# A vision transformer on one core: a second PSUM bank for a group of heads, a piece of the norm on GpSimd, and a new order of stages

## The chip, the cores and the metric

The kernel runs on one NeuronCore of a Trainium2 chip. The metric is the device time of one execution in microseconds (us), the median of the runs. Engines: PE is TensorE (PEld its weight loads), DVE is VectorE, ACT is ScalarE, POOL is GpSimd, SP issues the transfers.

## The reference

A two-layer vision transformer on 64 images of 3 x 224 x 224, all in float32:

```python
h = tokens(x)                       # 14 x 14 patches of 16 x 16 + class token + position: (64, 197, 192)
h = h + attn0(layernorm(h))         # one head of width 192
h = h + moe_ffn(layernorm(h))       # one of 3 experts per image, chosen by the mean token; 192 -> 768 -> 192
h = h + attn1(layernorm(h))         # 12 heads of width 16, then a projection
h = h + ffn1(layernorm(h))          # 191 patch tokens: 192 -> 768 -> 192; 6 class tokens: routed pairs of weights
```

## The kernel before, in words

Two images are in flight: `p = 0` (a, the first) and `p = 1` (b, the second), each with its own tiles and its own four PSUM banks `b[0]` to `b[3]` (2 KB a partition each). A token row is split into T = 2 tiles of 99 partitions. 32 pairs of images are worked through; one turn of the loop (28 turns in the loop, four written out) does every stage once for both images.

A stage is a name in `FLOW`. Each engine runs through the same list of stages in the same order and does its own part of each; semaphores tie the parts together. `MERGE` says how the list of a and that of b are interleaved: each letter "a" or "b" takes the next stage of that image, "r" puts one of seven regroup copies (GpSimd) there; b's list begins at stage `B_FIRST`. Stages in `AHEAD` belong to the next pair of images. So an engine never goes past a stage whose input is missing, even if a later stage is ready.

The stages that matter here:

- `x0`, `x1`: TensorE turns the regrouped pixels of both images in six tiles; VectorE and ScalarE copy them to `xT` (L1006, L1228). `x1`'s tiles reuse the banks of `x0`'s.
- `tok0`, `tok1`: patch embedding. `q0 v0 s0 p0 o0`: first layer's attention. `route`: TensorE forms the routing logits in bank 3, VectorE follows with seven short instructions. `load`: SP fetches the chosen expert's weights.
- `stat1` to `stat4`: VectorE takes mean and variance, GpSimd makes `rstd` (an add, L607, and a power, L609). `norm1` to `norm4`: VectorE writes the normalised tokens `xn`, 192 wide, and 64 of the columns a second time behind them, four `tensor_scalar` in all (L996). `turn1` to `turn4`: TensorE transposes `xn` (L688), ScalarE takes the high part, VectorE the low part (L1021); after `turn2` VectorE also sums the tokens (`xsum`), and `turn2` uses bank 3.
- `qk1_0`, `qk1_1`, `v1`: second layer's queries, keys, values. VectorE makes the low parts (L1080), SP puts high and low parts by three transfers each into `q_stack` and `k_stack`.
- `max0` to `max5`, `maxT`: row maxima of the scores. `att0` to `att11`: scores of one head on TensorE (banks 0 and 1 in turn, L836), exponential on ScalarE into a ring of six (L1272). At `att5`, `att9` and `att13` TensorE also multiplies four heads' probabilities by the values (L849, into bank 2) and VectorE reads that bank three times:

```python
v.stream_shuffle(sums1[p][:], b[2][:, 0:SP_], ...)                        # L1098
v.reciprocal(inv1[p][:], sums1[p][:])                                     # L1100
v.tensor_tensor(headT[p][:, gr, :], b[2][:, 0:SP_], inv1[p][:], ALU.mult) # L1102 -> heads_ready
```

The second and third group wait for `heads_ready` of the one before (L844). `proj` waits for the third (L853, matmuls at L663).
- `hid0`, `out0`, `hid1`, `out1`: the two feed-forward layers.

Many matmuls are recorded by the helper at L663; they are told apart by their tiles.

Of the kernel before, what the change touches and what calls it, by code (L numbers as in the profile page):

```python
# [17 lines left out]
ALU = mybir.AluOpType  # L18
# [6 lines left out]
D = 192  # L25
# [3 lines left out]
T = 2  # L29
SP_ = R * T  # L30
# [38 lines left out]
B_FIRST = 31  # L69
MERGE = ("baaaraaarbbbrbbabbabbababaraaabbbbbababbaabbaabbbraabaababbbaaabaaaababaaaababab"  # L70
         "araaabbbrababaabbaabbaabababbaaabbababbbbbb")
# [33 lines left out]
TOK_BANK = 2  # L105
TURN_BANK = {1: 0, 2: 3, 3: 1, 4: 0}
# [3 lines left out]
def vit_kernel(nc, x, tok_w, tok_b, cls_tok, pos, attn_w, wg, w1, b1, w2, b2, w_qkv, w_proj, b_proj,  # L110
               fc1_w, fc1_b, fc2_w, fc2_b, gate_pair, atom_in_w, atom_in_b, atom_out_w, atom_out_b,
               balance, out, scratch):
    with ExitStack() as ctx:
# [6 lines left out]
        def both(name):  # L120
            return [sem(f"{name}_{p}") for p in range(2)]
# [152 lines left out]
        xn_ready, xn_turned, xnT_ready = both("xn_ready"), both("xn_turned"), both("xnT_ready")  # L274
        xn_high, g_high = both("xn_high"), both("g_high")
# [72 lines left out]
        def head(n):  # L348

            return (n % 2) * HALF + n // 2  # L350
# [221 lines left out]
        def _(pool):  # L572
# [37 lines left out]

            run_stages(pool, stages)
# [4 lines left out]
        def _(pe):  # L616
# [97 lines left out]
            def stages(name, p, it):  # L714
# [59 lines left out]
                elif name == "route":  # L774
                    pe.wait_ge(xsum_ready[p], it + 1)
                    accumulate(b[3][0:R, ROUTED:ROUTED + EXPERTS],
# [50 lines left out]
                elif name[0] == "att":  # L827
# [11 lines left out]
                    if s % 4 == 1 and s > 4:  # L839

                        gr = s // 4 - 1
                        pe.wait_ge(p1_ready[p], HEADS * it + 4 * gr + 4)
                        if gr:
                            pe.wait_ge(heads_ready[p], GROUPS * it + gr)  # L844
                        for kt in range(T):
                            rows = R if kt == 0 else R - 1
                            for h in range(4 * gr, 4 * gr + 4):
                                r = (h % 4) * 32
                                last = t_.matmul(b[2][r:r + 32, 0:SP_], vals[p][0:rows, kt, head(h), :], ring(p, h)[0:rows, kt, :],  # L849
                                                 start=(kt == 0), stop=(kt == T - 1))  # L850
                        last.then_inc(heads_done[p], 1)
# [56 lines left out]
        def _(dve):  # L908
# [81 lines left out]
            def apply_norm(p, it, n):  # L990
# [3 lines left out]
                for t in range(T):  # L994
                    for at, lo in ((0, 0), (D, 128)):
                        last = v.tensor_scalar(xn[p][:, t, at:at + D - lo], norm_source(p, n)[:, t, lo:D],  # L996
                                               moments[p][:, t, 0:1], rstd[p][:, t:t + 1], ALU.subtract, ALU.mult)
                last.then_inc(xn_ready[p], 1)

            def stages(name, p, it):  # L1000
# [93 lines left out]
                elif name[0] == "att" and name[1] % 4 == 1 and name[1] > 4:  # L1094
# [3 lines left out]
                    v.stream_shuffle(sums1[p][:], b[2][:, 0:SP_], [HD + i % HD for i in range(2 * HD)]).then_inc(sums1_ready[p], 1)  # L1098
# [3 lines left out]
                    v.tensor_tensor(headT[p][:, gr, :], b[2][:, 0:SP_], inv1[p][:], ALU.mult).then_inc(heads_ready[p], 1)  # L1102
# [218 lines left out]
```

## Time and profile before

| | |
|---|---|
| median of 3 runs | 3085.68 us (3084.01 to 3088.59) |
| profiled execution | 3087.1 us, span 3085.3 us |
| mean granted TensorE clock | 0.949 |
| busy: PE, PEld | 2781.4 us (90%), 2576.9 us (84%) |
| busy: DVE, ACT, POOL | 2025.1 us (66%), 1407.5 us (46%), 358.4 us (12%) |
| DMA | 238.85 MB, mean 77 GB/s |

The span is the time from the first to the last instruction of that execution; the small rest lies around it. Busy times count the engine's own instructions, not its waits. A granted clock of 1.00 is 2.4 GHz, one of 0.50 is 1.2 GHz.

### The profile page before, as it was taken

Reading aid. Unit: us, or ns where it says so; the run is one execution under the profiler, and the core shown is the slowest. Engines: PE = TensorE matmul, PEld = TensorE weight load, DVE = VectorE, ACT = ScalarE, POOL = GpSimd, SP = SyncE. Lnnn points to the kernel's source line nnn. Section 1 sums busy time; section 2 is a strip of 40 time slices with the busy share of each in tenths; the row PEclk is TensorE's granted clock in tenths of the full one; section 3 lists DMA queues with packets and bytes.
Section 4 is the critical chain, followed back from the end, with each engine's and each line's share of the span. In section 5 each row is a group of like instructions: output and inputs, shape, how many; then the busy total and the mean of one; then the engine's idle time right before and its main releaser. Section 6 shows DMA issues by size and latency. Waiting matters only on the chain.

```text
span 3085.3 us, 63497 instructions
## 1 busy us (share of the span) xinstructions
PE 2781.4 (90%) x23190; PEld 2576.9 (84%) x23190; DVE 2025.1 (66%) x5096; ACT 1407.5 (46%) x2902; POOL 358.4 (12%) x746
## 2 busy tenths in 40 slices
PE   6699999999999999999999999999999999998868
PEld 4588988898888888888988888889888988888756
DVE  4466676667666766676677667766766676677434
ACT  2245444454454445445544454454444444544421
POOL 0111011111111111111111111111111111110000
PEclk9799999999999999999999999999999999999868
DMA  4322222122222212222222222222222222222130
GB/s 119 105 66 79 90 88 66 63 90 88 67 78 90 78 58 81 90 65 81 86 88 67 66 86 88 67 78 90 88 63 66 90 87 67 78 75 67 59 82 19
DMA packets 101374, 238.85 MB, mean 77 GB/s; under 512 B 24950, under 2 KB 78471, under 8 KB 90316
## 3 DMA queue, kind: packets, MB, share of 16 engines
q1 hardware_dynamic: 101324, 238.18, 25.2%
q8 instruction: 32, 0.52, 0.1%
q14 instruction: 18, 0.15, 0.0%
HBM read 164.70 MB, written 13.82 MB: 58 GB/s over the span
## 4 chain that ended last, share of the span: by engine, by line
PE 70%; DVE 21%; issue 4%; ACT 3%; POOL 1%; SPq 1%; DMA 1%; DVEq 0%; ACTq 0%; POOLq 0%
PE banks L663 42%; PE banks L708 16%; DVE inv L1100 7%; PE banks L818 4%; DVE hx L996 4%; DVE sums L1098 2%; DVE stats L982 2%; PE banks L688 2%; PE banks L836 2%; ACT xT L1228 1%; PE banks L849 1%; DVE hx L1073 1%; PE banks L763 1%; DVE headT L1102 1%; DVE xnT L1021 1%
## 5 line engine op out<-in xcount | busy, mean ns | idle before, releaser
L1089 DVE TENSOR_REDUCE nmax<-banks 99x4 f32<-99x788 f32 x384 | 360.1, 973 | 79.4 <-PE banks L818 78.0
L607 POOL TENSOR_TENSOR var_eps<-moments,eps 99x2 f32<-99x2 f32 x256 | 50.3, 196 | 2561.0 <-DVE moments L987 2561.0
L1272 ACT ACTIVATE probs_rest<-banks 99x396 f32<-99x396 f32 x512 | 231.7, 499 | 240.9 <-PE banks L836 233.5
L849 PE MATMUL banks<-probs_rest,vals 99*32 99x198 f32 (+1 forms) x2048 | 182.5, 373 | 120.8 <-DVE headT L1102 117.9
L663 PE MATMUL banks<-tok_wT,xT 128*99 128x192 f32 x1536 | 274.6, 330 | 10.4 <-ACT xT L1228 10.4
L836 PE MATMUL banks<-q_stack,shared 128*99 128x198 f32 x1536 | 253.5, 280 | 27.3 <-ACT probs_first L1272 27.1
L1100 DVE RECIPROCAL inv<-sums 128x198 f32<-128x198 f32 x192 | 267.2, 1392 | 6.6
L708 PE MATMUL banks<-fc_wT,hidT 128*99 128x192 f32 x1536 | 270.4, 326 | 0.0
L708 PE MATMUL banks<-w_sb,hidT 128*99 128x192 f32 x1536 | 268.1, 326 | 0.0
L663 PEld LDWEIGHTS banks<-tok_wT,xT 128*99 128x99 f32 x1536 | 243.5, 167 | 16.0 <-DVE xT L1006 15.4
L836 PEld LDWEIGHTS banks<-q_stack,shared 128*99 128x99 f32 x1536 | 184.9, 172 | 78.9 <-ACT probs_first L1272 38.8
L708 PEld LDWEIGHTS banks<-w_sb,hidT 128*99 128x99 f32 x1536 | 243.2, 166 | 0.0
L708 PEld LDWEIGHTS banks<-fc_wT,hidT 128*99 128x99 f32 x1536 | 240.7, 166 | 0.0
L663 PE MATMUL banks<-tokT,fc_wT 128*128 128x198 f32 x1920 | 233.4, 281 | 1.2 <-DVE tokT L1021 1.2
L1255 ACT ACTIVATE hidT<-banks,fc_bc 128x198 f32<-128x198 f32 x384 | 142.6, 423 | 195.0 <-PE banks L663 195.0
L663 PEld LDWEIGHTS banks<-tokT,fc_wT 128*128 128x128 f32 x1920 | 228.1, 198 | 1.5 <-DVE tokT L1021 1.5
L663 PE MATMUL banks<-xnT,shared 128*128 128x198 f32 x1920 | 228.6, 276 | 0.0
L663 PEld LDWEIGHTS banks<-xnT,shared 128*128 128x128 f32 x1920 | 221.1, 193 | 0.0
L818 PE MATMUL banks<-shared,q_stack 127*99 127x198 f32 x1536 | 205.3, 273 | 11.2 <-DVE nmax L1089 5.3
L849 PEld LDWEIGHTS banks<-probs_rest,vals 99*32 99x32 f32 (+1 forms) x2048 | 81.0, 118 | 159.2 <-DVE headT L1102 127.5
L663 PE MATMUL banks<-proj_wT,headT 128*99 128x192 f32 x768 | 163.2, 360 | 38.3 <-DVE headT L1102 37.5
L818 PEld LDWEIGHTS banks<-shared,q_stack 127*99 127x99 f32 x1536 | 171.4, 169 | 13.9 <-DVE nmax L1089 7.1
(189 smaller groups left out, 5240.8 us busy)
## 6 DMA issues: line engine op xcount, KB each, us to landing
shared<-w_split SPq DMA_DIRECT2D x64, 1152.0 KB
xin<-in_x_dram SPq DMA_DIRECT2D x32, 1176.0 KB
w_sb<-in_L_ffn_W_dram SPq DMA_DIRECT2D x64, 576.0 KB, 5.7
q_stack<-hi SPq DMA_DIRECT2D x128, 148.5 KB, 2.5
shared<-hi SPq DMA_DIRECT2D x128, 148.5 KB, 2.5
q_stack<-low SPq DMA_DIRECT2D x64, 148.5 KB, 2.3
shared<-low SPq DMA_DIRECT2D x64, 148.5 KB, 2.5
out_dram<-hx SPq DMA_DIRECT2D x64, 73.5 KB
```

What stands on the lines that cost most here:

```text
L663: last = t_.matmul(dst, a, b, start=(j == 0), stop=(j == len(pairs) - 1))
L688: last = t_.transpose(b[:, k * SP_ + t * R:k * SP_ + (t + 1) * R], xn[p][:, t, k * 128:(k + 1) * 128], ident[0:R, 0:R])
L708: t_.matmul(b[0:R, t * D:(t + 1) * D], hidT[p][:, c, t * R:(t + 1) * R], w[:, c, :], start=(c == 0), stop=False)
L818: last = t_.matmul(b[n % 4][0:R, t * SP_:(t + 1) * SP_], q_stack[p][0:MAX_ROW, n, t * R:(t + 1) * R], k_stack[p][0:MAX_ROW, n, :], start=T ...
L836: last = t_.matmul(b[s % 2][0:R, kt * SP_:(kt + 1) * SP_], k_stack[p][:, s, kt * R:(kt + 1) * R], q_stack[p][:, s, :], start=True, stop=True)
L849: last = t_.matmul(b[2][r:r + 32, 0:SP_], vals[p][0:rows, kt, head(h), :], ring(p, h)[0:rows, kt, :], start=(kt == 0), stop=(kt == T - 1))
L982: last = v.bn_stats(stats[p][:, t, :], norm_source(p, n)[:, t, :])
L996: last = v.tensor_scalar(xn[p][:, t, at:at + D - lo], norm_source(p, n)[:, t, lo:D], moments[p][:, t, 0:1], rstd[p][:, t:t + 1], ALU.subtr ...
L1089: v.tensor_reduce(nmax1[p][:, :, 2 * j:2 * j + 2].rearrange("p t h -> p h t"), src, AX, ALU.max, negate=True).then_inc(nmax1_ready[p], 1)
L1100: v.reciprocal(inv1[p][:], sums1[p][:]).then_inc(inv1_ready[p], 1)
L1255: last = s_.activation(hidT[p][:, c, :], b[HIDDEN_BANK[layer][j]][:, (c % 2) * SP_:(c % 2 + 1) * SP_], ACT.Gelu, bias=bias[:, c:c + 1], sc ...
L1272: s_.activation(ring(p, s).rearrange("p k s -> p (k s)"), b[s % 2][0:R, 0:T * SP_], ACT.Exp).then_inc(p1_ready[p], 1)
```

## The change

Three things. The second group of heads (`att9`) goes to bank 3 instead of bank 2; the third group then waits only for the first to be read, the second waits until `turn2`'s sum has left bank 3, and `route` waits until the second group has been read. Of norm's four instructions, the second copy of the 64 columns of the first tile is written by GpSimd, and the transposes wait for it as well. `FLOW` and `MERGE` are new: among others `o0`, `stat2`, `norm2` and `turn2` come before most of the `att` stages, `x1` directly behind `x0`, `qk1_1` ahead of `v1`. The merged list of one turn becomes (a: first image, b: second; letters R are regroups, a minus marks a stage of the previous turn's pair):

```
a:hid0_0 a:hid0_1 a:hid0_2 b:att2- a:R0 b:att3- a:out0_0 b:turn2- a:out0_1 a:stat3 b:att4- b:att5- b:att6-
a:norm3 b:att7- b:att8- b:att9- b:att10- b:att11- a:turn3 b:att12- b:att13- a:stat1 b:route- a:norm1 a:qk1_0
a:qk1_1 a:v1 b:proj- a:turn1 b:stat4- b:norm4- b:tok0- b:load- a:q0 a:v0 b:turn4- b:tok1- a:max0 a:max1
b:hid1_0- b:hid1_1- b:hid1_2- a:max2 a:max3 a:R1 b:out1_0- a:max4 a:max5 b:out1_1- a:maxT a:s0 b:hid0_0 b:hid0_1
a:p0 a:R2 b:hid0_2 a:o0 a:stat2 a:att0 b:out0_0 a:norm2 a:att1 b:out0_1 a:R3 a:att2 b:stat3 a:R4 a:att3 a:turn2
a:att4 a:att5 a:R5 a:att6 a:att7 b:norm3 a:att8 a:att9 a:att10 a:att11 a:att12 b:turn3 a:att13 b:stat1 a:route
b:norm1 b:qk1_0 b:qk1_1 a:proj a:R6 b:v1 a:x0 b:turn1 a:x1 a:stat4 b:q0 b:v0 a:norm4 a:tok0 b:max0 a:load
a:turn4 b:max1 a:tok1 b:max2 a:hid1_0 b:max3 b:max4 a:hid1_1 b:max5 a:hid1_2 b:maxT b:s0 a:out1_0 b:p0 a:out1_1
b:o0 b:stat2 b:att0 b:norm2 b:att1
```

Before, it was, from the same stage to the second image's `att3`:

```
a:hid0_0 a:hid0_1 a:hid0_2 a:R0 a:out0_0 a:out0_1 a:stat3 a:R1 b:att4- b:att5- b:att6- a:R2 b:att7- b:att8-
a:norm3 b:att9- b:att10- a:turn3 b:att11- b:att12- a:stat1 b:turn2- a:norm1 b:att13- a:qk1_0 a:R3 a:v1 a:qk1_1
a:turn1 b:route- b:proj- b:stat4- a:q0 b:norm4- a:v0 b:tok0- b:load- a:max0 a:max1 b:turn4- b:tok1- a:max2 a:max3
b:hid1_0- b:hid1_1- b:hid1_2- a:R4 a:max4 a:max5 b:out1_0- a:maxT a:s0 b:out1_1- a:p0 b:hid0_0 b:hid0_1 b:hid0_2
a:att0 a:att1 a:o0 b:out0_0 a:att2 a:att3 a:stat2 a:norm2 b:out0_1 a:att4 b:stat3 a:att5 a:att6 a:att7 a:att8
b:norm3 a:att9 b:turn3 a:att10 b:stat1 a:att11 a:R5 a:att12 a:turn2 a:att13 b:norm1 b:qk1_0 b:v1 a:R6 a:route
b:qk1_1 a:proj b:turn1 a:x0 a:stat4 b:q0 b:v0 a:x1 a:norm4 b:max0 b:max1 a:tok0 a:load b:max2 a:turn4 b:max3
a:tok1 b:max4 b:max5 a:hid1_0 a:hid1_1 a:hid1_2 b:maxT b:s0 a:out1_0 b:p0 a:out1_1 b:att0 b:att1 b:o0 b:att2 b:att3
```

The diff, cut to its core:

```diff
-FLOW = ("""hid0_0 hid0_1 hid0_2 out0_0 out0_1 stat3 norm3 turn3 stat1 norm1 qk1_0 v1 qk1_1 turn1 q0 v0 max0
-        max1 max2 max3 max4 max5 maxT s0 p0 att0 att1 o0 att2 att3 stat2 norm2 att4 att5 att6 att7 att8 att9
-        att10 att11 att12 turn2 att13 route proj x0 stat4 x1 norm4 tok0 load turn4 tok1 hid1_0 hid1_1 hid1_2
-        out1_0 out1_1""")
+FLOW = ("""hid0_0 hid0_1 hid0_2 out0_0 out0_1 stat3 norm3 turn3 stat1 norm1 qk1_0 qk1_1 v1 turn1 q0 v0 max0
+        max1 max2 max3 max4 max5 maxT s0 p0 o0 stat2 att0 norm2 att1 att2 att3 turn2 att4 att5 att6 att7
+        att8 att9 att10 att11 att12 att13 route proj x0 x1 stat4 norm4 tok0 load turn4 tok1 hid1_0 hid1_1
+        hid1_2 out1_0 out1_1""")
...
+HEADS_BANK = [2, 3, 2]
...
+                if name[:4] == "norm":
+                    n = int(name[4])
+                    pool.wait_ge(rstd_ready[p], norm_count(n, it))
+                    if not (n == 1 and isinstance(it, int) and it == 0):
+                        pool.wait_ge(xn_turned[p], norm_count(n, it) - 1)
+                    pool.nop(nofuse=True)
+                    g.tensor_scalar(xn[p][:, 0, D:DD], norm_source(p, n)[:, 0, 128:D], moments[p][:, 0, 0:1],
+                                    rstd[p][:, 0:1], ALU.subtract, ALU.mult).then_inc(xn_tail[p], 1)
...
             def turn_tokens(p, it, n, b):
                 pe.wait_ge(xn_ready[p], norm_count(n, it))
+                pe.wait_ge(xn_tail[p], norm_count(n, it))
...
                 elif name == "route":
                     pe.wait_ge(xsum_ready[p], it + 1)
+                    if not isinstance(it, int) or it:
+                        pe.wait_ge(heads_ready[p], GROUPS * it - 1)
...
-                        if gr:
-                            pe.wait_ge(heads_ready[p], GROUPS * it + gr)
+                        if gr == 1 and not (isinstance(it, int) and it == PAIRS - 1):
+                            pe.wait_ge(xsum_ready[p], it + 2)
+                        if gr == 2:
+                            pe.wait_ge(heads_ready[p], GROUPS * it + 1)
...
-                                last = t_.matmul(b[2][r:r + 32, 0:SP_], ...
+                                last = t_.matmul(b[HEADS_BANK[gr]][r:r + 32, 0:SP_], ...
...
-                for t in range(T):
-                    for at, lo in ((0, 0), (D, 128)):
+                for t, at, lo in ((0, 0, 0), (1, 0, 0), (1, D, 128)):
```

VectorE's shuffle and product read `b[HEADS_BANK[gr]]` accordingly.

## Rows read from the trace of the kernel before

**Rows 1.** Waits of TensorE: engine, line, for whom; us in total, times, longest.
```profile
PE banks L849 <- DVE headT L1102: 117.9, 109, 2.0
```

**Rows 2.** Busy us in stretches (times from the span's start); PEclk is the granted clock.
```profile
1509.82:1598.51 88.69, 82.58 (x710) 77.20 (x709) 60.94 (x156) 43.18 (x89) 11.02 (x23) 0.96 0.25 78
1598.51:1687.17 88.66, 81.57 (x710) 76.31 (x709) 60.35 (x155) 43.07 (x89) 11.03 (x23) 0.98 0.24 75
1587.49:1594.32 6.83, 6.66 (x46) 5.47 (x47) 6.53 (x16) 2.28 (x5) 2.01 (x4) 0.50 0.00 0
1642.10:1645.51 3.41, 3.41 (x11) 3.14 (x12) 2.33 (x10) 0.39 (x2) 0.00 (x0) 0.50 0.41 117
1636.93:1639.94 3.01, 2.98 (x34) 2.80 (x30) 2.66 (x11) 0.99 (x2) 1.45 (x3) 1.00 0.00 0
1553.35:1559.40 6.05, 6.05 (x47) 6.05 (x47) 5.31 (x20) 1.38 (x4) 1.45 (x3) 1.00 0.35 101
1643.37:1644.58 1.21, 1.21 (x5) 1.11 (x5) 1.06 (x8) 0.39 (x2) 0.00 (x0) 0.50 0.52 152
```

**Rows 3.** Timeline of TensorE, second image's heads: start, us, what; [idle before <-releaser].
```profile
1628.53 0.54 PE L836 MATMUL banks<-q_stack,shared 128*99 128x198 f32 x4
...
1630.82 0.82 PE L836 MATMUL banks<-q_stack,shared 128*99 128x198 f32 x4 [0.41 <-ACT probs_first L1272]
1632.81 0.36 PE L849 MATMUL banks<-probs_rest,vals 99*32 99x198 f32 x2 [1.16 <-DVE headT L1102]
...
1633.62 0.43 PE L836 MATMUL banks<-q_stack,shared 128*99 128x198 f32 x2
...
1636.12 0.88 PE L849 MATMUL banks<-probs_rest,vals 99*32 99x198 f32 x16 [1.21 <-DVE headT L1102]
...
1642.07 2.24 PE L663 MATMUL banks<-proj_wT,headT 128*99 128x192 f32 x6 [1.21 <-DVE headT L1102]
```

**Rows 4.** Timeline of TensorE, first image's heads, of two periods.
```profile
1582.44 0.54 PE L836 MATMUL banks<-q_stack,shared 128*99 128x198 f32 x4
...
1672.82 0.54 PE L836 MATMUL banks<-q_stack,shared 128*99 128x198 f32 x4
...
1675.11 0.82 PE L836 MATMUL banks<-q_stack,shared 128*99 128x198 f32 x4 [0.41 <-ACT probs_first L1272]
1676.89 0.36 PE L849 MATMUL banks<-probs_rest,vals 99*32 99x198 f32 x2 [0.96 <-DVE headT L1102]
...
1680.21 0.88 PE L849 MATMUL banks<-probs_rest,vals 99*32 99x198 f32 x16 [1.00 <-DVE headT L1102]
```

**Rows 5.** Timeline of VectorE, second image's heads, and a norm2 further on.
```profile
1629.57 0.62 DVE L982 BATCH_NORM_STATS2 stats<-hx 99x6 f32<-99x192 f32 x2
...
1630.55 0.38 DVE L1098 STREAM_SHUFFLE sums<-banks 128x198 f32<-128x198 f32 x1
...
1632.67 1.11 DVE L996 TENSOR_SCALAR hx<-hx,moments,rstd 99x192 f32<-99x192 f32 x4
...
1638.60 1.29 DVE L996 TENSOR_SCALAR hx<-tok_out,moments,rstd 99x192 f32<-99x192 f32 x4 [0.25 <-POOL rstd L609]
...
1641.94 1.03 DVE L1080 SCALAR_TENSOR_TENSOR low<-hi,banks 96x396 fp32r<-96x396 f32 x2
...
1671.40 1.11 DVE L996 TENSOR_SCALAR hx<-h_tok,moments,rstd 99x192 f32<-99x192 f32 x4 [1.08 <-POOL rstd L609]
```

**Rows 6.** Timeline of ScalarE, second image's heads.
```profile
1630.27 0.89 ACT L1272 ACTIVATE probs_first<-banks 99x396 f32<-99x396 f32 x2 [0.46 <-PE banks L836]
```

**Rows 7.** Timeline of GpSimd there.
```profile
1637.78 0.69 POOL L609 TENSOR_TENSOR rstd<-var_eps,minus_half 99x2 f32<-99x2 f32 x1
1638.43 0.61 POOL L595 COPY xg<-xin 84x512 f32<-84x512 f32 x1
```

**Rows 8.** DMA issues of the page: KB each, median us to landing.
```profile
w_sb<-in_L_ffn_W_dram SPq DMA_DIRECT2D x64, 576.0 KB, 5.7
q_stack<-hi SPq DMA_DIRECT2D x128, 148.5 KB, 2.5
```

More of the change, by code:

```diff
@@ L61 @@
 TWO_AHEAD = ["x0", "x1", "tok0", "tok1"]
[L62 to L65 removed]
+FLOW = ("""hid0_0 hid0_1 hid0_2 out0_0 out0_1 stat3 norm3 turn3 stat1 norm1 qk1_0 qk1_1 v1 turn1 q0 v0 max0
+        max1 max2 max3 max4 max5 maxT s0 p0 o0 stat2 att0 norm2 att1 att2 att3 turn2 att4 att5 att6 att7
+        att8 att9 att10 att11 att12 att13 route proj x0 x1 stat4 norm4 tok0 load turn4 tok1 hid1_0 hid1_1
+        hid1_2 out1_0 out1_1""")
 STAGES = [(n[:3], int(n[3:])) if n[:3] in ("att", "max") and n != "maxT" else n for n in FLOW.split()]
[L69 to L71 removed]
+B_FIRST = 30
+MERGE = ("aaabrbabaabbbabbbbbabbabaaaababbbbbbaabbaabbbaarbaabaabbarbaaabaabrabraaaaraabaa"
+         "aaabababbbarbabaabbaabaabababbababbababbbbb")
 def merged_order():
@@ L274, in vit_kernel @@
         xn_ready, xn_turned, xnT_ready = both("xn_ready"), both("xn_turned"), both("xnT_ready")
+        xn_tail = both("xn_tail")
         xn_high, g_high = both("xn_high"), both("g_high")
@@ L848, in stages @@
                                 r = (h % 4) * 32
-                                last = t_.matmul(b[2][r:r + 32, 0:SP_], vals[p][0:rows, kt, head(h), :], ring(p, h)[0:rows, kt, :],
+                                last = t_.matmul(b[HEADS_BANK[gr]][r:r + 32, 0:SP_], vals[p][0:rows, kt, head(h), :], ring(p, h)[0:rows, kt, :],
                                                  start=(kt == 0), stop=(kt == T - 1))
@@ L993, in apply_norm @@
                     dve.wait_ge(xn_turned[p], norm_count(n, it) - 1)
-                for t in range(T):
-                    for at, lo in ((0, 0), (D, 128)):
-                        last = v.tensor_scalar(xn[p][:, t, at:at + D - lo], norm_source(p, n)[:, t, lo:D],
-                                               moments[p][:, t, 0:1], rstd[p][:, t:t + 1], ALU.subtract, ALU.mult)
+                for t, at, lo in ((0, 0, 0), (1, 0, 0), (1, D, 128)):
+                    last = v.tensor_scalar(xn[p][:, t, at:at + D - lo], norm_source(p, n)[:, t, lo:D],
+                                           moments[p][:, t, 0:1], rstd[p][:, t:t + 1], ALU.subtract, ALU.mult)
                 last.then_inc(xn_ready[p], 1)
@@ L1097, in stages @@
                     dve.nop(nofuse=True)
-                    v.stream_shuffle(sums1[p][:], b[2][:, 0:SP_], [HD + i % HD for i in range(2 * HD)]).then_inc(sums1_ready[p], 1)
+                    v.stream_shuffle(sums1[p][:], b[HEADS_BANK[gr]][:, 0:SP_], [HD + i % HD for i in range(2 * HD)]).then_inc(sums1_ready[p], 1)
                     dve.wait_ge(sums1_ready[p], GROUPS * it + gr + 1)
@@ L1101, in stages @@
                     dve.wait_ge(inv1_ready[p], GROUPS * it + gr + 1)
-                    v.tensor_tensor(headT[p][:, gr, :], b[2][:, 0:SP_], inv1[p][:], ALU.mult).then_inc(heads_ready[p], 1)
+                    v.tensor_tensor(headT[p][:, gr, :], b[HEADS_BANK[gr]][:, 0:SP_], inv1[p][:], ALU.mult).then_inc(heads_ready[p], 1)
                 elif name == "proj":
```

## Prediction

> **What bounds the kernel now.** I read the waits of TensorE first, then its busy time per stretch, then the timelines of the two attention stretches, and VectorE and GpSimd there. A "period" is one turn of the loop, from one x0 to the next: both images, every stage once. There are 32; I count 31 full ones.
>
> The reader should see that TensorE works nearly all the time and that its largest wait by far is for VectorE's headT at the group of heads [rows 1]. A period takes 88.66 us of which TensorE is busy 81.57, so 7.09 us are idle [rows 2]. They sit in two places. In the second image's attention TensorE waits 0.41 us for an exponential, then 1.16, 1.21 and 1.21 us for headT: at att9, at att13 and at proj [rows 3]. In the first image's it waits 0.41, 0.96 and 1.00 [rows 4]. The rest, some 0.7, are short waits at turns, projections and x copies.
>
> Why headT: each group of four heads is written into bank 2 and read by VectorE in shuffle, reciprocal and product. From the shuffle at 1630.55 to the next instruction at 1632.67 that is 2.12 us [rows 5], while TensorE makes the next group in 1.1 us or so. With one bank the next group waits for the product.
>
> The clock matters too. In each period one spell runs at 1.2 GHz instead of 2.4: 6.83 us at 1587.49, inside the first image's heads, or 3.41 us at 1642.10, from the second image's proj on [rows 2]; before both TensorE had just waited for headT [rows 3, 4]. The same stages, att4 to the next x0, took 16.07 us with the spell (1582.44 to 1598.51) and 14.35 without (1672.82 to 1687.17) [rows 2, 4]. A spell costs about 1.7 us.
>
> **The change, part by part.** I lay out the two stretches again in the new order, with the old durations. Times below count from the first score of att4.
>
> *Other bank, second image.* att8's 0.41 stays: it is an exponential behind two others (0.89 us for a pair [rows 6]). att9 starts its group at once, at 3.12 (1632.81 less the wait): the 1.16 is gone, and the group ends at 3.99 instead of 5.16. VectorE is now the question. In order it does: the first layer's add and statistics to 2.0; group 0 to 4.1; norm3 to 5.0; group 1 to 7.2; turn3's low part (some 0.5) to 7.6; group 2 to 9.76 [rows 5]. It has no pause in this.
>
> TensorE goes on 0.81 after the start of group 1 and needs 0.54 for two pairs of scores [rows 3], so it reaches turn3 at 4.47 and waits for norm3 until 5.09: 0.62. The third group follows after 0.28 without a wait, since bank 2 was read at 4.2; the 1.21 at att13 is gone. But route, which writes bank 3, now waits for group 1's product: TensorE is there at 5.09 + 0.28 + 0.81 = 6.18, the product at 7.22, so 1.04. Then route and the three projections (0.5 and 3.0 us [rows 2]) run to 10.7, and proj finds group 2 ready since 9.8: the third wait for headT is gone.
>
> What is late next is the second image's norm4. VectorE after 9.7: stat1 0.97, route's seven short instructions 1.2 [rows 2], norm1 0.9, two low parts 1.03, the add after proj and turn1's low part (taken as another 1.0), stat4 0.97 to 15.5; GpSimd's rstd, for which VectorE waits 1.08, to 16.6; norm4 to 17.5 [rows 5]. TensorE after 10.7: proj, q0, v0 and tok0 (6.05 [rows 2]) and turn1 0.35, to 17.1. So turn4 waits 0.5, and 0.7 with the delay below. Sum: 0.41 + 0.62 + 1.04 + 0.70 = 2.77, against 0.41 + 1.16 + 1.21 + 1.21 = 3.99. Gain 1.22.
>
> *Other bank, first image.* The new list puts att2, att3 and turn2 directly before att4; formerly the second image's out0_1 stood between. By the same steps as above: the exponentials of att2 and att3 are awaited, 0.28 + 0.21. att8 and att9 wait 0.47 + 0.13 for theirs. Group 1 goes through, but VectorE carries the same chain: turn3 waits for norm3 0.36, the third group for its last exponential 0.25, route for group 1's product 0.79. proj is covered by the second image's two projections. VectorE is behind by then: stat1, route, norm1, two low parts, the add and only then the two xT copies, which x1 (now close behind x0, no longer behind q0 and v0) waits for: 0.56, and 0.4 more by the next part. Sum 3.45, against what the period's 7.09 leaves for this part, 7.09 - 3.99 = 3.10. Loss 0.35.
>
> *GpSimd's piece.* One of norm's four instructions goes from VectorE, four times an image. The four take 1.11 us [rows 5]; with one of the two narrow ones gone, 0.89. GpSimd's own price is not in the trace. Its copy of 512 columns takes 0.60, 64 columns by that rate 0.08; its pow of only two columns takes 0.69 [rows 7]. Between these ends I take 0.3, nearer to the copy, which is as simple an operation. Where VectorE comes late to the norm (norm3) the piece has long been written and 0.22 us is saved; that is in the sums. Where VectorE stands waiting for rstd (norm2, norm4, mostly norm1) both start together. There the trace shows a collision: norm1 beside a GpSimd copy took 1.29 instead of 1.11 [rows 5, 7]. So I take nothing saved there: 0.2 late at norm4; and 0.4 at the second image's norm1, because regroup 6 stands right behind the piece. The bounds are 0 and 0.69 a norm.
>
> The Trainium skill says, in "SBUF — State Buffer", section "Who interferes with whom", that a VectorE tensor_scalar in its two-port mode and a GpSimd instruction take one port pair in turn, the first for its whole instruction, while the other is fully blocked. The 1.29 beside the copy agrees in kind. By that rule each norm that starts together with its piece loses the piece's whole length, which is the third rival.
>
> *Moves without a price.* turn2, with ScalarE's copy, VectorE's low part and xsum, now lies under out0_1; group 1's new wait for xsum falls 1.4 us or more after it is met. qk1_1 ahead of v1 brings its three DMAs forward; max0 comes 3 us or more after the last low part's issue, and such a DMA lands in 2.5 [rows 8]. The first image's expert load goes out some 13 us before hid0_0, and w2, last in the queue, takes 5.7 [rows 8]. On SP the out DMAs now stand ahead of maxT's two: att0 still has 0.8 us to spare, and if that goes it costs what is lacking. Regroups move on GpSimd; regroup 6 is done about 0.9 us before x0's third tile.
>
> **Sum.** 1.22 - 0.35 = 0.87 us a period, x 31 = 27 us, the spell of low clock kept at one a period. The profiled execution took 3087.1 us (span 3085.3 and 1.8 around it): 3060, and 1.4 less against the median of 3085.7: 3059.
>
> **Rivals.**
> 1. *The low clock goes as well.* The spells came after waits for headT; all five long ones go, and two stand in their place, before route. If none remains, another 1.7 x 31 = 53 us: 3006; half of them, 3032. Against it: my layout keeps 2.4 us of idle within 7.5 us in the first image's heads, where 2.5 within 6 stood before.
> 2. *A second spell a period (slower).* The waits are shorter but more numerous, and both stretches now lie after one (route, x1, turn4). One more spell in each period gives 3059 + 53 = 3112. It decides from 0.87 / 1.7, so from a second spell in every other period on, the kernel is slower. For it: both places have shown one already [rows 2].
> 3. *The change does not do what it says: the waits only move.* VectorE has no pause from the first add to stat4, so what bounds the stretch is its work, not the bank. If GpSimd's piece holds up VectorE for the upper 0.69 where I took 0.2 (the second image's norm4) and 0.4 (its norm1), 0.8 of the 0.87 is gone: 3084, no change.
>
> **How the numbers follow.** Forecast 0.40, with its own range of 0.8 us a period: 3034 to 3084. First rival 0.22, second 0.25, third 0.13. Within 0.2% (6 us, what a measurement here can tell from no change) lie most of the third and the edges of the forecast and the second: 0.10. Faster by more: 0.63; slower: 0.27. For eight in ten I take 3000, just past the first rival, to 3105, short of the full second one.
>
> **What would show it.** TensorE's wait for headT at the heads' line (117.9 us now [rows 1]) falls to next to nothing; new waits for headT stand before route (L663), some 0.8 to 1.0 each; turn3's and turn4's transposes wait 0.3 to 0.7 for the norm; an x1 transpose waits for an xT copy; the idle time of a period falls from 7.1 to about 6.2. The prediction is wrong if the granted clock differs from one spell a period, if VectorE pauses inside the stretches (then the waits come from elsewhere), or if the pieces on GpSimd last over 0.6 us.

## The result and the profile after

The changed kernel takes 3006.67 us (median of 4 runs, 3002.89 to 3007.5), the kernel before beside it 3087.14: ratio 0.9738 [0.9721, 0.9755], 80 us or 2.6% faster. The forecast was 3059 in a range of 3000 to 3105. The direction and the places of the new waits came out; the size did not: the gain is three times the 27 us of the sum. The step that failed most is the first image's sum, forecast as a loss of 0.35 us of TensorE's idle time a period and measured as a gain of 1.0.

Where the 80 us lie, by the starts of x0 in both profiled executions: 58.6 in the 28 turns of the loop (2.1 each), 19.0 behind the last x0 (239.1 to 220.1), 2.6 ahead of the loop; the class part at the end became 0.5 longer.

Two periods and the spells of low clock in them (start and end; us, then busy us of PE, PEld, DVE, ACT, POOL, granted clock, DMA share, GB/s), kernel after:

```profile
1391.74:1480.11 88.37, 84.47 (x710) 79.36 (x709) 59.68 (x150) 42.71 (x89) 17.57 (x32) 0.94 0.27 81
1480.11:1565.64 85.53, 82.02 (x711) 76.65 (x710) 57.61 (x145) 42.56 (x89) 16.89 (x31) 0.98 0.25 78
1429.24:1436.07 6.83, 6.64 (x37) 6.55 (x38) 6.24 (x22) 1.76 (x5) 1.77 (x3) 0.50 0.09 27
1473.61:1477.02 3.41, 3.41 (x22) 3.39 (x22) 3.17 (x10) 0.17 (x1) 0.28 (x2) 0.50 0.00 0
1517.99:1521.40 3.41, 3.41 (x21) 3.39 (x22) 3.17 (x11) 0.08 (x1) 0.20 (x1) 0.50 0.00 0
```

Over 27 turns there are 37 spells: eleven periods have two (some 88.5 us), 15 have one (some 85.6) and the last has none. Before, each period had one: 3.41 us long in ten, as in the second period of [rows 2], and 6.83 in the other 17. Idle is 3.90 and 3.51 in these two periods, where the second of [rows 2] had 7.09; the means are 3.75 after and 6.52 before.

The waits of TensorE after (engine, line, for whom; us in total, times, longest), against [rows 1]:

```profile
PE banks L675 <- DVE headT L1118: 41.4, 63, 2.4
PE banks L701 <- POOL hx L620: 35.1, 35, 6.0
PE banks L851 <- ACT probs_first L1288: 26.8, 65, 0.5
PE banks L701 <- DVE hx L1012: 18.6, 31, 0.7
PE banks L740 <- DVE xT L1022: 8.5, 19, 0.5
```

The heads' own line is gone from the list; headT is awaited by the helper's line, which is route. L701 is turn3 and turn4, L740 is x1. Second image's heads, TensorE, against [rows 3]:

```profile
1422.21 0.54 PE L851 MATMUL banks<-q_stack,shared 128*99 128x198 f32 x4
...
1424.51 0.82 PE L851 MATMUL banks<-q_stack,shared 128*99 128x198 f32 x4 [0.40 <-ACT probs_first L1288]
...
1427.30 0.56 PE L701 MATMUL banks<-ident,hx 99*128 99x99 f32 x4 [0.62 <-DVE hx L1012]
1427.79 0.88 PE L866 MATMUL banks<-probs_rest,vals 99*32 99x198 f32 x16
...
1429.43 0.91 PE L675 MATMUL banks<-wgT,xsum 128*99 128x3 f32 x4 [0.76 <-DVE headT L1118]
...
1442.68 0.53 PE L701 MATMUL banks<-ident,hx 99*128 99x99 f32 x4 [0.39 <-POOL hx L620]
```

After att4's first score come att8, turn3, the third group, route and turn4. From 1422.21, turn3 starts at 5.09 and route at 7.22: the two times that the prediction's layout gave. The spell of 6.83 us begins at 1429.24, 0.19 us before route's wait ends. First image's heads, against [rows 4]:

```profile
1468.75 0.82 PE L851 MATMUL banks<-q_stack,shared 128*99 128x198 f32 x4 [0.40 <-ACT probs_first L1288]
...
1471.79 0.88 PE L866 MATMUL banks<-probs_rest,vals 99*32 99x198 f32 x16 [0.20 <-ACT probs_rest L1288]
...
1473.16 0.61 PE L675 MATMUL banks<-wgT,xsum 128*99 128x3 f32 x4 [0.49 <-DVE headT L1118]
```

The norms of VectorE in the second image's stretch (norm3, norm1, norm4), against [rows 5], and GpSimd there, against [rows 7]:

```profile
1426.36 0.88 DVE L1012 TENSOR_SCALAR hx<-hx,moments,rstd 99x192 f32<-99x192 f32 x3
...
1434.06 0.90 DVE L1012 TENSOR_SCALAR hx<-tok_out,moments,rstd 99x192 f32<-99x192 f32 x3
...
1441.56 0.89 DVE L1012 TENSOR_SCALAR hx<-hx,moments,rstd 99x192 f32<-99x192 f32 x3 [1.20 <-POOL rstd L611]
```

```profile
1425.55 0.58 POOL L620 TENSOR_SCALAR hx<-hx,moments,rstd 99x64 f32<-99x64 f32 x1 [0.26 <-POOL rstd L611]
...
1434.18 0.86 POOL L620 TENSOR_SCALAR hx<-tok_out,moments,rstd 99x64 f32<-99x64 f32 x1 [0.25 <-POOL rstd L611]
...
1441.68 0.86 POOL L620 TENSOR_SCALAR hx<-hx,moments,rstd 99x64 f32<-99x64 f32 x1 [0.25 <-POOL rstd L611]
1442.47 0.60 POOL L597 COPY xg<-xin 84x512 f32<-84x512 f32 x1
```

The piece takes 0.58 us alone (ahead of norm3) and 0.86 beside VectorE's norm. VectorE's three instructions take 0.88 to 0.90 either way, and the regroup copy that once ran into a norm now stands behind the piece.

### The profile page after: what moved, and what is told of

Read it like the earlier page. It is cut to its first block, busy times and chain, and to the rows that moved or that the text cites. A ratio compares the mean times of both kernels' runs of the same rounds, so it can differ in the third digit from the quotient of the medians.

```text
span 3005.7 us, 64321 instructions
## 1 busy us (share of the span) xinstructions
PE 2790.3 (93%) x23190; PEld 2588.1 (86%) x23190; DVE 1950.7 (65%) x4840; ACT 1390.8 (46%) x2902; POOL 555.8 (18%) x1002
## 4 chain that ended last, share of the span: by engine, by line
PE 70%; DVE 20%; issue 4%; POOL 3%; ACT 1%; DMA 1%; SPq 1%; DVEq 0%; POOLq 0%; ACTq 0%
PE banks L675 41%; PE banks L721 17%; DVE inv L1116 7%; PE banks L833 5%; DVE stats L999 2%; DVE sums L1114 2%; DVE hx L1012 2%; PE banks L701 2%; POOL rstd L611 1%; DVE hx L1089 1%; PE banks L851 1%; PE banks L740 1%; POOL hx L620 1%; DVE xnT L1037 1%; DVE headT L1118 1%
## 5 line engine op out<-in xcount | busy, mean ns | idle before, releaser
L675 PE MATMUL banks<-tokT,fc_wT 128*128 128x198 f32 x1920 | 241.1, 279 | 1.3 <-DVE tokT L1037 1.2
L1288 ACT ACTIVATE probs_first<-banks 99x396 f32<-99x396 f32 x256 | 117.5, 498 | 191.1 <-PE banks L851 190.7
L675 PE MATMUL banks<-xnT,qk_wT 128*96 128x198 f32 x1280 | 193.0, 329 | 2.1 <-DVE xnT L1037 2.1
L701 PE MATMUL banks<-ident,hx 99*128 99x99 f32 x1024 | 136.0, 256 | 57.2 <-POOL hx L620 35.1
L611 POOL TENSOR_TENSOR rstd<-var_eps,minus_half 99x2 f32<-99x2 f32 x256 | 182.3, 712 | 20.1
```

Source lines behind the costliest of these rows:

```text
L611: g.tensor_tensor(rstd[p][:], var_eps[p][:], minus_half[0:R, 0:T], ALU.pow).then_inc(rstd_ready[p], 1)
L675: last = t_.matmul(dst, a, b, start=(j == 0), stop=(j == len(pairs) - 1))
L1288: s_.activation(ring(p, s).rearrange("p k s -> p (k s)"), b[s % 2][0:R, 0:T * SP_], ACT.Exp).then_inc(p1_ready[p], 1)
```

## The experiments

All times are medians with the ratio to the kernel before of the same chip. The table has, over the same 27 turns of the loop, the period, TensorE's idle time in it, and the time at 1.2 GHz in it (from the trace's clock record). "Spares" are spare matmuls that fill TensorE's waits; they are explained below.

```
kernel                                   us      period  idle   at 1.2 GHz
before                                   3087    88.74   6.52   5.56
piece alone (pool_only)                  3057    87.66   6.31   4.55
bank alone (bank_only)                   3135    90.37   6.29  10.49
order alone (order_only)                 3178    91.65   6.27  13.40
order and piece (order_pool)             3177    91.65   5.72  15.04
order and bank (order_bank)              3017    86.85   5.10   3.03
after                                    3007    86.68   3.75   6.07
before, 71 spares (fill_before)          3208    93.15   4.65   4.42
before, 27 spares (fill_before_wide)     3039    87.19   2.36   0.00
piece alone, spares (fill_pool_wide)     3024    86.76   2.20   0.00
bank alone, spares (fill_bank_wide)      3026    86.91   2.42   0.00
order alone, spares (fill_order_wide)    3071    88.49   3.86   0.88
order and bank, spares (fill_order_bank) 2991    86.12   2.39   0.00
after, 34 spares (fill_after)            2941    84.50   1.12   0.00
after, 18 spares (fill_half)             2938    84.50   2.01   0.00
after, spares at route (fill_route)      2941    84.53   2.67   0.13
two pieces at norm3 (fill_two_pieces)    2931    84.15   1.98   0.00
```

### The parts one by one

**order_only**: the changed kernel with one bank for all groups and all four norm instructions on VectorE.

```diff
-HEADS_BANK = [2, 3, 2]
+HEADS_BANK = [2, 2, 2]
...
+                        if gr:
+                            pe.wait_ge(heads_ready[p], GROUPS * it + gr)
```

> The new list of stages alone: all groups of heads in bank 2 with the old waits, the whole norm on VectorE. Theory (bank and order work together): att9 waits for group 0 and att13 for group 1 again; route and the projections start about 1.0 us later in each of the two attention stretches, 2 x 31 x 1.0 = 62 us over the changed kernel: about 3069 us, at most 20 us better than before. Rival (the order alone carries the gain, since VectorE's chain is the same length with one bank): within 15 us of the changed kernel, 3007 to 3022 us.

Measured 3177.81, ratio 1.0277 [1.0255, 1.0299]: 90 us slower, outside every case. Its idle time is near that of before (6.27 and 6.52); its time at 1.2 GHz is not. Two spells of one period (windows, columns as above), the first 0.6 us behind a wait of 1.18 us for headT, the second from within one of 1.54:

```profile
1410.79:1421.03 10.24, 9.41 (x66) 7.82 (x59) 8.31 (x27) 2.66 (x7) 0.89 (x2) 0.50 0.02 5
1458.58:1465.41 6.83, 6.02 (x41) 5.11 (x42) 5.19 (x19) 0.87 (x5) 1.06 (x3) 0.50 0.00 0
```

**order_bank**: the changed kernel without GpSimd's piece.

```diff
-                for t, at, lo in ((0, 0, 0), (1, 0, 0), (1, D, 128)):
+                for t in range(T):
+                    for at, lo in ((0, 0), (D, 128)):
```

> The new list and the second bank, the whole norm on VectorE. Theory (GpSimd's piece takes 0.2 us off VectorE's chain wherever the norm stands in it, twice to four times a period): 10 to 25 us slower than the changed kernel, 3017 to 3032 us. Rival (the piece costs as much as it saves, since the transposes wait for it in the end): 3000 to 3010 us.

Measured 3016.51, 0.9762 [0.9746, 0.9778], at the edge of what the theory gave. On the new order the bank is worth 161 us, the piece another 10; with the waits filled, as below, these are 80 and 50.

**order_pool**: order and piece with one bank.

```diff
-HEADS_BANK = [2, 3, 2]
+HEADS_BANK = [2, 2, 2]
```

> The new list and GpSimd's piece, all groups in bank 2 with the old waits. Theory (bank and order work together): like the list alone less what the piece gives, 3045 to 3065 us. Rival (the order carries it): 3007 to 3020 us.

Measured 3176.9, 1.0289 [1.0271, 1.0306]: a miss. Without the bank the piece gives nothing at the clock that was granted: the idle time is 0.55 us shorter, the time at 1.2 GHz 1.64 longer.

**bank_only**: the bank in the old order, where `turn2`, which uses bank 3, has to wait for it.

```diff
+HEADS_BANK = [2, 3, 2]
...
             def turn_tokens(p, it, n, b):
+                if n == 2 and (not isinstance(it, int) or it):
+                    pe.wait_ge(heads_ready[p], GROUPS * it - 1)
```

> The old list and the whole norm on VectorE, but the second group in bank 3; turn2, which writes bank 3, waits for group 1's product, and group 1 for the reading of o0. Theory (the bank needs the order): the wait moves from att9 to turn2, att13 starts when it did, 3080 to 3092 us. Rival (the bank alone frees about 1 us in each stretch): 3025 to 3040 us.

Measured 3135.41, 1.0144 [1.0128, 1.0161]: slower, a miss. TensorE's transposes in both stretches show where the waits went (turn3, turn2; turn3, turn2):

```profile
1390.11 0.56 PE L691 MATMUL banks<-ident,hx 99*128 99x99 f32 x4 [1.02 <-DVE hx L1001]
1392.32 0.56 PE L691 MATMUL banks<-ident,hx 99*128 99x99 f32 x4 [1.46 <-DVE headT L1107]
...
1432.96 0.56 PE L691 MATMUL banks<-ident,hx 99*128 99x99 f32 x4 [1.18 <-DVE hx L1001]
1435.16 0.89 PE L691 MATMUL banks<-ident,hx 99*128 99x99 f32 x4 [1.26 <-DVE headT L1107]
```

In the old order turn2 stands between att12 and att13 and takes over the wait for headT.

**pool_only**: the piece in the old order and with one bank.

```diff
+                    g.tensor_scalar(xn[p][:, 0, D:DD], norm_source(p, n)[:, 0, 128:D], moments[p][:, 0, 0:1],
+                                    rstd[p][:, 0:1], ALU.subtract, ALU.mult).then_inc(xn_tail[p], 1)
...
+                pe.wait_ge(xn_tail[p], norm_count(n, it))
...
+                for t, at, lo in ((0, 0, 0), (1, 0, 0), (1, D, 128)):
```

> The kernel before with nothing changed but GpSimd's piece of the norm. Theory: TensorE's waits for headT set its stretches and VectorE's 0.2 us a norm is no part of them, so the time moves by what the granted clock makes of it only: 3075 to 3095. Rival: the piece is worth by itself what it is worth on top of the new order and bank, some 10 us or more: 3070 or less; or GpSimd's 0.58 to 0.82 us a piece hold up the transposes: over 3100.

Measured 3056.75, 0.9892 [0.9876, 0.9909]: 34 us faster, the rival's side. Of 1.08 us a period some 0.3 is the 1.0 us less of low clock, an estimate by the price found below.

### The clock taken out

All five runs above differ from before by more in low clock than in idle time, so I filled the waits: spare matmuls, written to PSUM that nobody reads.

```diff
+            def spare(p, k, n):
+                for _ in range(n):
+                    t_.matmul(bank[p][k][0:R, 0:SP_], k_stack[p][:, 0, 0:R], q_stack[p][:, 0, :], start=True, stop=True)
...
+                        if s == 8 and not (isinstance(it, int) and it == PAIRS - 1):
+                            pe.wait_ge(xsum_ready[p], it + 2)
+                            spare(p, 3, FILL_8[p])
...
+                        if s == 11:
+                            pe.wait_ge(heads_ready[p], GROUPS * it + 1)
+                            spare(p, 2, FILL_11[p])
...
+                        if gr == 2:
+                            spare(p, 1, FILL_13[p])
```

**fill_after**, with counts for the first and the second image:

```diff
+FILL_8, FILL_11, FILL_13 = [4, 4], [3, 6], [7, 10]
```

> The changed kernel, with spare matmuls put where TensorE waits: four ahead of att8's scores, three or six ahead of the second group's end, seven or ten ahead of route; they write PSUM that nobody reads, the outputs stay the same. Theory: a spell of 1.2 GHz begins where TensorE has stood waiting; the spares keep it active in those places, so nearly all of the 6.07 us of low clock a period goes, and with it some 3 us in each of 28 turns and some of the 34.6 us of low clock behind the last x0: 2905 to 2930 against 3006. First rival: the spells come from something else (the mean load, the other stages) and stay: 3000 to 3015. Second rival: the spares delay what was on the path, 1 us or more a period: 3035 or more.

Measured 2940.58, 0.9513 [0.9496, 0.953]. The clock is as the theory has it, no spell in the loop; the time is 10 us above its range.

**fill_order_bank**: order_bank with the same three lists.

```diff
+FILL_8, FILL_11, FILL_13 = [4, 4], [3, 6], [7, 10]
```

> The new order and the second bank without GpSimd's piece (3016), with the same spare matmuls as in the run before. Theory: its 3.03 us of low clock a period goes, 1.5 us in each of 28 turns, and some of that behind the last x0: 2950 to 2970, and the piece is again worth about 10 us or less beside the filled changed kernel, or more where it shortens a wait that now decides. Rival: the spells stay: 3010 to 3025; or the spares delay the path: over 3030.

Measured 2990.77, 0.9676 [0.966, 0.9692]: the spells are gone, the gain of 26 us is below the range. At equal clock, beside fill_after, the piece is worth 50 us, not 10.

**fill_before**: 71 spares a turn in the waits of the kernel before.

```diff
+                        if gr == 1 and not (isinstance(it, int) and it == PAIRS - 1):
+                            spare(p, 3, FILL_9[p])
+                        if gr == 2:
+                            spare(p, 1, FILL_13[p])
                         if gr:
                             pe.wait_ge(heads_ready[p], GROUPS * it + gr)
```

> The kernel before, with spare matmuls in its waits for headT: four ahead of att8, twelve or fourteen ahead of the second group (in bank 3), eleven or thirteen ahead of the third (in bank 1), thirteen ahead of the second image's proj; written to PSUM that nobody reads. Theory: the 5.56 us of low clock a period goes, 2.8 us in each of 28 turns, and some of the tail's 69: 2990 to 3015 against 3087; then what is left between it and the filled changed kernel, some 80 to 90 us, is the waits alone. Rival: the spells do not hang on these waits: 3080 to 3100.

Measured 3207.69, 1.0381 [1.0363, 1.0398]: a miss, and none of the cases. Each turn TensorE stood at its top, at hid0_0 (timeline), and the instruction queue moved more:

```profile
1508.94 3.30 PE L664 MATMUL banks<-xnT,shared 128*128 128x198 f32 x14 [2.96 <-issue]
```

```profile
L664 PE MATMUL banks<-xnT,shared 128*128 128x198 f32 x1920 | 289.1, 320 | 81.0 <-issue 81.0
```

```profile
q8 instruction: 278, 4.55, 0.6%
```

The second fence is this matmul's group (busy us, mean ns; idle us before it), some 3.0 us a turn; the third the queue of instructions (packets, MB, share), for which the kernel after has:

```profile
q8 instruction: 32, 0.52, 0.1%
```

"issue" means that TensorE waited for nothing that the profile shows. The period less these 3.0 us is still 1.4 us above that of before, so the 71 spares were also longer than the waits, and low clock stayed (4.42).

**fill_before_wide**: the same with 27 spares of 396 columns.

```diff
-FILL_8, FILL_9, FILL_13, FILL_PROJ = [4, 4], [12, 14], [11, 13], [0, 13]
+FILL_8, FILL_9, FILL_13, FILL_PROJ = [2, 2], [4, 5], [4, 5], [0, 5]
```

> The kernel before with 27 spare matmuls of 396 columns a turn in its waits for headT, where the earlier try had 71 of 198 columns, overfilled the waits and made TensorE stand 3.0 us at the top of each turn. Theory: the 3.0 us go, as the instructions are fewer, the low clock of 5.56 us a period goes, and 3010 to 3040 is left; what then still lies between it and the filled changed kernel (2941) is the waits removed by order, bank and piece. Rival: the spells of before do not hang on the waits for headT: 3080 to 3110.

Measured 3039.18, 0.9845 [0.9829, 0.9862], at the upper edge of the theory's range, with no spell in the loop. These spares are not free. In the first image (att4, third group, next x0):

```profile
1297.14 0.54 PE L844 MATMUL banks<-q_stack,shared 128*99 128x198 f32 x4
...
1305.06 0.88 PE L861 MATMUL banks<-probs_rest,vals 99*32 99x198 f32 x16
...
1311.71 1.18 PE L732 MATMUL banks<-ident,xg 84*128 84x84 f32 x14
```

From att4 these stand at 7.92 and 14.57, where the period of before with no spell in this stretch has 7.39 and 14.35 [rows 2, 4]. So the filled kernel before is some 0.2 us a period slower than the waits alone would make it.

**fill_order_wide**: order_only with such spares.

```diff
+FILL_8, FILL_9, FILL_13 = [2, 2], [2, 5], [7, 3]
```

> The new order alone (one bank for all three groups, no piece on GpSimd: 3178), with spare matmuls of 396 columns in its waits: two ahead of att8, two or five ahead of the second group, seven or three ahead of the third; written to PSUM that nobody reads. Theory: the order's loss of 90 us is the granted clock and nothing else; its 13.4 us of low clock a period cost half of that, 6.7 us in each of 28 turns; without them, and with some 0.8 us a period for the spares themselves, 2990 to 3030. Rival: the order is slower in itself, by waits that the second bank removes: 3080 or more.

Measured 3071.11, 0.9929 [0.9909, 0.995], between theory and rival. One of its four times was 5515.16 us, which nothing here explains; the ratio is that of the other three (3061.61 to 3071.39). Beside the filled kernel before, 32 us remain, so some 58 of the 90 us lost were the clock. Seven spells of 3.41 us are left in 27 turns; the turns without one take 88.2 us, so 1.0 us a period is the order's own, and those with one take 89.3.

**fill_route** and **fill_half**: the changed kernel with spares ahead of route alone, and with about half in all three places.

```diff
-FILL_8, FILL_11, FILL_13 = [4, 4], [3, 6], [7, 10]
+FILL_13 = [7, 10]
```

```diff
-FILL_8, FILL_11, FILL_13 = [4, 4], [3, 6], [7, 10]
+FILL_8, FILL_11, FILL_13 = [2, 2], [2, 3], [4, 5]
```

> The changed kernel with spare matmuls in one place alone, seven or ten between the third group and route, none at att8 and ahead of the third group. Theory: every spell of 1.2 GHz in the loop began right behind route's wait, so this wait alone decides: no spell in the loop, and with 17 spares in place of 34 somewhat under the full filling: 2922 to 2941. Rival: the short waits ahead of it count as well, and a part of the 6.07 us of low clock a period stays: 2950 to 3000.

Measured 2941.46, 0.9521 [0.9505, 0.9537].

> The changed kernel with about half as many spare matmuls in all three places (two at att8, two or three ahead of the third group, four or five ahead of route). Theory: the full filling costs some 0.9 us a period by itself (84.50 against 86.68 less half of 6.07), half of it half as much, and the spells stay away: 2922 to 2935. Rival: half is too little to keep the clock up and spells come back in some turns: 2945 to 3000.

Measured 2938.31, 0.9516 [0.9501, 0.9532], just above the range. fill_route leaves one spell in 27 turns, so filling route's wait is enough to take the spells away. 17, 18 or 34 spares give one period, 84.5, so their number costs nothing here. The second image's stretch of fill_half (att4, turn3, route):

```profile
1387.16 0.53 PE L859 MATMUL banks<-q_stack,shared 128*99 128x198 f32 x4
...
1392.25 0.56 PE L702 MATMUL banks<-ident,hx 99*128 99x99 f32 x4 [0.28 <-DVE hx L1025]
1393.55 0.71 PE L730 MATMUL banks<-q_stack,shared 128*99 128x198 f32 x5
1394.38 0.60 PE L676 MATMUL banks<-wgT,xsum 128*99 128x3 f32 x4
```

turn3 at 5.09 and route at 7.22 behind att4, as without spares: the times that VectorE's norm3 and product set have not moved, and the spares only fill what TensorE would stand.

### Bank and piece by themselves at full clock

**fill_bank_wide**: bank_only with wide spares at att8, ahead of turn3 and ahead of turn2.

```diff
+FILL_8, FILL_10, FILL_TURN = [2, 2], [5, 4], [5, 6]
...
                 if n == 2 and (not isinstance(it, int) or it):
+                    spare(p, 2, FILL_TURN[p])
                     pe.wait_ge(heads_ready[p], GROUPS * it - 1)
```

> The second bank alone in the old order (3135), with spare matmuls of 396 columns in its waits: two ahead of att8, four or five ahead of turn3, five or six ahead of turn2, which in this order waits for the second group's bank. Theory: the bank's loss of 48 us is low clock alone (10.49 against 5.56 us a period), and in the old order the bank gives nothing even at full clock, as turn2 only takes over the wait: 3020 to 3050, level with the filled kernel before (3039). Rival: at full clock the bank is worth here what it is in the new order, some 2 us a period: 2975 to 2995.

Measured 3025.72, 0.9794 [0.9778, 0.9811]: the theory's case; 0.28 us a period less than the filled kernel before.

**fill_pool_wide**: fill_before_wide with the piece (pool_only's diff) beside these spares:

```diff
+FILL_8, FILL_9, FILL_13, FILL_PROJ = [2, 2], [4, 5], [4, 5], [0, 5]
```

> The kernel before with GpSimd's piece of the norm and the wide spare matmuls (without the piece 3039). Theory: VectorE's chain sets the stretches, and 0.2 us comes off it at each of eight norms a period; of these 1.76 us between 1.0 and 1.6 a period reach the end, as in the new order, where the piece was worth 1.6 at full clock: 2990 to 3012. Rival: the piece is worth that only with the new order and the second bank, here no more than what it gave without spares on the idle time (0.2 us a period): 3025 or more.

Measured 3024.21, 0.9791 [0.9775, 0.9807]: above the theory's range, by 1 us short of the rival's; 0.43 us a period less than the filled kernel before.

**fill_two_pieces**: fill_half, and at norm3 GpSimd writes the second tile's narrow columns too.

```diff
+                    for t in range(2 if n == 3 else 1):
+                        last = g.tensor_scalar(xn[p][:, t, D:DD], norm_source(p, n)[:, t, 128:D], ...
...
-                for t, at, lo in ((0, 0, 0), (1, 0, 0), (1, D, 128)):
+                for t, at, lo in ((0, 0, 0), (1, 0, 0), (1, D, 128))[:2 if n == 3 else 3]:
```

> The changed kernel with half the spare matmuls (2938), and at norm3 GpSimd writes the narrow columns of the second tile as well, so VectorE has two instructions there in place of three. Theory: at norm3 VectorE comes late and GpSimd has long been done; another 0.2 us at two norms a period comes off VectorE's chain: 2922 to 2932. Rival: norm3 is no longer on the path at full clock: 2934 to 2942; or GpSimd's second piece comes late and turn3 waits: over 2945.

Measured 2931.41, 0.9486 [0.947, 0.9502]: 0.35 us a period of the 0.44 that two norms could give. It is the fastest version, 75 us under the changed kernel.

## Why the prediction was right and where it was wrong

**The bank, second image: right in place, too small.** The three waits for headT went; waits at att8, turn3, route and turn4 came as named. Means over 27 turns, forecast beside measured: att8 0.41 and 0.41, turn3 0.62 and 0.62, route 1.04 and 0.76, turn4 0.70 and 0.40: 2.77 and 2.19. Before, this stretch had 3.98 (3.99 forecast). Gain 1.79, not 1.22.

**The first image: this step failed.** "Sum 3.45 against 3.10, loss 0.35" was 1.55 against 2.54, a gain of 1.0. Forecast and measured: att4/5 0.49 and 0.06, att8/9 0.60 and 0.41, turn3 0.36 and 0.12, att13 0.25 and 0.20, route 0.79 and 0.49, x1 0.96 and 0.27. Together the sum had 0.87 us a period; the idle time fell by 2.77 (6.52 to 3.75). Three groups of terms make most of the difference of 1.9:

- Both route terms are 0.3 too large, 0.58 together, though route's start in the second image (7.22) was exact: what stands ahead of it took longer than laid out. The layout had TensorE ready for route at 6.18; by the trace the wait begins at 6.46 (1427.79 and 0.88). The third group started 0.49 behind turn3 and not 0.28, and the trace counts a wait from the modelled end of the matmuls before, 0.07 later than the 0.81 that the layout gave them. How the first image's 0.30 splits is not shown.
- GpSimd's piece was charged twice as a delay, 0.2 at turn4 and 0.4 at x1. At turn4 it is the piece that TensorE waits for, but it ends only 0.09 behind VectorE's part of the norm (1442.54 and 1442.45); at x1 no delay came, as norm1 kept its 0.90 beside the piece. turn4 and x1 are 0.30 and 0.69 too large, and these delays are 0.5 of it.
- In the first image the waits for exponentials (att4/5, att8/9) and for norm3 (turn3) are 0.86 too large together; no run takes these apart further.

With att13's 0.05 that is 2.48. Against it stands that the one period that I took had 7.09 idle, where the mean is 6.52: the wait of 1.00 ahead of the first image's third group [rows 4] stood in ten of 27 turns, and in the 17 with the long spell ahead of it some 0.1 was left.

**GpSimd's piece: the wrong side of the lock, and too small a saving.** I took 0.3 us for it; it takes 0.58 alone and 0.86 beside VectorE. That price hardly mattered, as VectorE was not the one held up. The saving was put at 0.22 us a norm, and only at norm3. What the piece takes off VectorE is more. The wide instructions of norm2 in order_bank, and then in the kernel after (count; busy us, mean ns):

```profile
L1001 DVE TENSOR_SCALAR hx<-h_tok,moments,rstd 99x192 f32<-99x192 f32 x128 | 64.2, 502 | 67.3 <-POOL rstd L610 67.3
```

```profile
L1012 DVE TENSOR_SCALAR hx<-h_tok,moments,rstd 99x192 f32<-99x192 f32 x128 | 42.9, 378 | 68.9 <-POOL rstd L611 68.8
```

And VectorE's busy time (the third of the busy times) over 27 periods, order_bank, then after:

```profile
353.79:2698.85 2345.06, 2207.35 (x19118) 2062.09 (x19117) 1662.28 (x4186) 1150.59 (x2403) 298.84 (x621) 0.98 0.26 80
```

```profile
350.49:2690.94 2340.45, 2239.29 (x19118) 2097.93 (x19117) 1582.81 (x3970) 1150.66 (x2403) 465.20 (x838) 0.96 0.26 80
```

79.5 us, 2.9 a period, where eight norms by 0.22 are 1.76. The rest fits collisions with the regroup copy, which now stands behind the piece: in order_bank, 152 of the 512 wide norm instructions ran beside such a copy and took 573 ns on average, the others 373, and 33 of the 512 narrow ones took 608, the others 306; in the changed kernel none runs beside a copy, and no wide one took over 460. That makes some 1.3 us a period, an estimate, for the 1.2 that were left. At full clock 1.6 of the 2.9 reaches the end (86.12 to 84.50).

The Trainium skill, "SBUF — State Buffer", section "Who interferes with whom", says that whichever of the two engines issues first holds the shared pair for its whole instruction and the other is fully blocked. The trace agrees that the one that comes second loses: VectorE starts some 0.12 us ahead (1434.06 and 1434.18), and GpSimd's 0.58 became 0.86. It does not show a full block of VectorE, whose second and third instructions ran beside the piece and lost nothing. The rival that I priced by this rule had the roles the other way round.

**The order: an unpriced loss that the bank pays back.** The prediction's moves of stages stood without a price. At full clock the order alone costs 1.0 us a period (87.19 to 88.2 in the turns without a spell), the bank alone gives 0.28, the piece alone 0.43: by themselves a loss of 0.3. Order and bank together give 1.07 (87.19 to 86.12), the piece on top 1.62: 2.69 in all. The new order brings turn2 out of the bank's way, the bank lets the groups run through, and then VectorE's chain sets the end, so that the piece counts; no filled run has the piece with the order but without the bank. Laying out the whole, as the prediction did, was the right way; its sum is what was mis-sized. These figures lean on the filled kernel before, which its spares delay by some 0.2 us a period, so that the 2.69 is some 2.5 by the waits alone. In fill_order_wide and fill_pool_wide the first image's third group comes some 0.35 later than without spares, too, so the values of the single parts are good to some 0.3.

**The clock: more spells, in nearly the same time.** The sum kept one spell a period. Before there were 27 in 27 turns, 5.56 us a period at 1.2 GHz; after there are 37, mostly shorter, 6.07 us a period. A spell was priced at 1.7 us by a stretch with one of 6.83, so 0.25 of its length; measured it is 0.36 after (86.68 less 84.50, over 6.07), 0.28 before (88.74 less 87.19, over 5.56; 0.32 with the 0.2 of its spares) and 0.33 in fill_order_wide (89.3 less 88.2, over 3.41). So low clock costs 2.2 us a period after and 1.6 to 1.8 before, which is most of why the period fell by 2.06 and not by the 2.77 of idle time. The first rival's 3006 was met by luck, in the number and not in the mechanism: the low clock did not go, the waits did. The second rival's mechanism, more spells, is real: it decided order_only, order_pool and bank_only.

**The signs named for being wrong.** All three came: 37 spells in place of 27; pieces on GpSimd of 0.58 to 0.86 us where 0.6 was the limit; and, in the second image's stretch, VectorE standing 2.15 us for TensorE ahead of the add after proj, in the period whose spell of 6.83 us covers that stretch (at 1438.04).

**The tail.** 31 periods times the gain counted the part behind the last x0 as three periods like any other, but it became 19.0 us shorter; there the low clock fell from 69.1 to 34.6 us. At 0.28 to 0.36 us for each of these that would be 10 to 12 us, an estimate; no run takes the rest apart.

Open: why order_bank, with 1.35 us more idle time a period than the changed kernel, has half its low clock (3.03 and 6.07). Nothing here predicts a spell from the lengths of the waits.

## What to carry to other kernels

Set the start of a stage against its old start rather than the wait ahead of it: route's start was exact (7.22) where its wait was 0.28 too large. Judge parts of a change at one clock: where TensorE stands for 0.5 to 1 us at a time, the granted clock can hide or turn round what a change is worth (order_only lost 90 us, and 32 with both kernels' waits filled), and a few spare matmuls in those waits both show this and take it away (65 to 68 us off the changed kernel). Where they stand after the wait for the exponentials, as in fill_before_wide, look whether they delay the next stage. A second bank is worth little (0.28 us a period) while another stage in the order waits for that bank.

## What the runs showed of the hardware

- In the loop, spells of 1.2 GHz lasted 3.41, 6.83 or 10.24 us; in the runs without spares each began within a wait of TensorE of 0.5 to 1.6 us or at most 2.3 us behind one. The Trainium skill, "TensorE: Matmul & The Clock Gate", section "A second HAM failure mode: psum-queue depth-cycling", tells of a clock that falls when TensorE pauses between groups of matmuls while PSUM banks are cycled; the runs agree as to the pauses, as the spells went when route's wait was filled (6.07 to 0.13 us a period).
- 71 more matmuls a turn made TensorE stand some 3.0 us at the top of each turn, with 246 more instruction packets (278 for 32), 4.03 MB, 16.4 KB each; 34 more did not (34 packets). The Trainium skill, "Runtime: NRT & Kernel Launch", section "Instruction fetch mechanics", has fetches in blocks of 16 KiB, and a stall at a taken branch whose target is no longer held; the packet's size and the stall's place agree.
- A `tensor_scalar` of 99 x 64 float32 takes GpSimd 0.58 us alone and 0.82 to 0.86 beside VectorE's norm.
